# Patch embedding with 16 products instead of 18 per image, all in the phase of the row maxima

**Profile.** How to read it: one execution, slowest core, us unless ns; L and a number is a source line. 1 busy time by engine, 2 the same in 40 slices (tenths; PEclk the granted TensorE clock), 3 DMA queues, 4 the chain that set the end, 5 groups by cost and what they waited for, 6 DMA issues and landing times. The chain is left out here.

```text
span 2871.0 us, 73949 instructions
## 1 busy us (share of the span) xinstructions
PE 2629.1 (92%) x25846; PEld 1932.8 (67%) x25846; DVE 1725.2 (60%) x7896; ACT 1536.1 (54%) x3185; POOL 959.3 (33%) x1827
## 2 busy tenths in 40 slices
PE   5799999999999999999999999999999998699965
PEld 4577777777777777777777777777777775355532
DVE  5366666666666666666666666666666665211133
ACT  1466666666666666666666666666666654111100
POOL 4244344443443344334433333443333332000000
PEclk8799999999999999999999999999999997799988
DMA  4333333333333333333333333333333321699989
GB/s 106 86 98 101 99 98 99 100 100 100 99 99 97 99 99 100 99 99 99 99 100 98 98 99 94 100 100 97 96 99 99 100 82 40 210 314 318 297 249 286
DMA packets 380049, 355.56 MB, mean 124 GB/s; under 512 B 37820, under 2 KB 345021, under 8 KB 379678
## 3 DMA queue, kind: packets, MB, share of 16 engines
q1 hardware_dynamic: 342310, 292.68, 36.5%
q10 hardware_dynamic: 37368, 58.15, 6.5%
HBM read 194.45 MB, written 40.30 MB: 82 GB/s over the span
## 5 line engine op out<-in xcount | busy, mean ns | idle before, releaser
L1006 DVE CUSTOM_DVE_ANT_0 ps<-ps,late 128x325 f32<-128x325 f32 (+2 forms) x2304 | 748.4, 397 | 7.9 <-PE ps L484 4.0
L731 ACT ACTIVATE prob<-ps 128x590 f32<-128x590 f32 x768 | 493.1, 660 | 144.7 <-PE ps L510 140.3
L441 PE MATMUL ps<-window_w,xp 108*98 108x193 f32 x2304 | 501.2, 336 | 0.6 <-DVE window_w L963 0.6
L484 PE MATMUL ps<-kst,qst 99*128 99x325 bf16 (+2 forms) x2304 | 330.6, 253 | 38.7 <-DVE negmax L1006 31.4
L441 PEld LDWEIGHTS ps<-window_w,xp 108*98 108x98 f32 x2304 | 337.3, 166 | 4.3 <-issue 1.7
L484 PEld LDWEIGHTS ps<-kst,qst 99*128 99x128 bf16 (+1 forms) x2304 | 199.5, 106 | 184.4 <-DVE negmax L1006 136.7
L1006 DVE DVE_READ_ACCUMULATOR2_ANT negmax<- 128x1 f32 (+1 forms) x2304 | 320.9, 139 | 0.0
L525 PE MATMUL ps<-prob,vaug 128*32 128x324 f32 (+2 forms) x4608 | 286.2, 340 | 0.0
L684 PE MATMUL ps<-xt,wqk 97*128 97x324 f32 (+1 forms) x768 | 251.6, 451 | 1.7 <-ACT xt L731 1.7
L1198 POOL TENSOR_TENSOR rot<-by 128x324 f32<-128x324 f32 x64 | 56.2, 878 | 560.9 <-DVE by L1105 560.9
L731 ACT ACTIVATE xp<-xw 108x1764 f32<-108x1764 f32 x64 | 221.2, 3456 | 0.0
(11 more groups left out here) (227 smaller groups left out, 5808.8 us busy)
## 6 DMA issues: line engine op xcount, KB each, us to landing
xw<-in_x_dram SPq DMA_DIRECT2D x384, 189.0 KB
qst<-part SPq DMA_DIRECT2D x768, 60.8 KB
w<-in_L_ffn_fc_weight_dram ACTq DMA_DIRECT2D x32, 1152.0 KB, 10.4
kst<-part SPq DMA_DIRECT2D x384, 81.0 KB
w<-in_L_ffn_fc_weight_dram SPq DMA_DIRECT2D x32, 768.0 KB, 8.2
h_held<-h_new SPq DMA_DIRECT2D x64, 288.0 KB, 3.7
kst<-part SPq DMA_DIRECT2D x768, 20.2 KB
w<-in_L_ffn_fc_weight_dram SPq DMA_DIRECT2D x64, 192.0 KB, 10.3
```

The source lines that it names most:

```text
L441: mm = pe.matmul(ps[0:TILE, BK7, half * (D + 1):(half + 1) * (D + 1)], xp[:, q, TILE * half:TILE * (half + 1)], window_w[:, q, :], start=( ...
L484: mm = pe.matmul(ps[0:nq, bk, col:col + keys], qst[i][0:MAX_ROW, h, q0:q0 + nq], kst[i][0:MAX_ROW, h, 0:keys], start=True, stop=True)
L731: return nc.scalar.activation(out_, in_, f, **kw)
L1006: last = dve.tensor_tensor_reduce(out=ps[0:nq, bk, col:col + keys], in0=ps[0:nq, bk, col:col + keys], in1=late[0:nq, gone:gone + keys], sc ...
```

**Timings so far.**

- time, median of 3 runs: 2869.64 us (2865.58 to 2873.95)
- profiled execution: 2872.74 us, span 2871.0 us
- TensorE busy: 2629.1 us, 92%
- VectorE busy: 1725.2 us, 60%
- ScalarE busy: 1536.1 us, 54%
- GpSimd busy: 959.3 us, 33%
- stretch 600 to 2200 us: steps in it: 44, so 36.4 us a step
- copies of `yraw` on ScalarE, one: 437 ns, three a step
- copy of `xp` on ScalarE: 3459 ns, one a step
- square `xsq` on ScalarE: 1674 ns, one a step

**Task.**

```python
# x: (64, 3, 224, 224), txt: (64, 128, 192), all float32
xs = concat([x] + [x shifted by one pixel left, right, up, down], axis=1)      # 15 channels
t = the 14 x 14 patches of 16 x 16 pixels, flattened to 16*16*15 = 3840 values
h = ((t - mean(t)) * rsqrt(var(t) + 1e-5) * ln_gamma + ln_beta) @ W + b         # (64, 196, 192)
h = concat([h, txt], axis=1)                                                  # 324 tokens an image
h = h + attention(layernorm(h))        # 12 heads of 16, rotary, causal, one sink a head, fp32 results
h = h + soft_moe(layernorm(h))         # 64 slots; dispatch and combine softmax; one expert a slot
```

**Modification.** The two outermost columns of the 18 (one on each side) no longer have a position of their own. The 16 inner columns are 8 positions for each of the two copies on 108 partitions. The two outer columns matter only for the 16 inner rows x 3 channels, 96 values for a patch, and these are laid on 12 further partitions x 8 positions. So one product has 120 partitions, and there are 8 x 2 = 16 products and 8 strips. GpSimd takes the outer columns out of the image tile (`sides`), and two transfers on SyncE's queue place them in `xp`; the weights are placed in the same way, once.

The places are changed with it. All 16 products stand in the first loop of the heads, none in the second. The strips stand behind head 5 in one piece, the small sums of squares behind head 0 of the second loop instead of head 4, and VectorE's copy of the statistics before its softmax work. The products with the values for four heads stand together again (behind heads 5 and 9 and behind the loop). The three copies of their sums, `heads_out`, go from ScalarE to VectorE. ScalarE's exponentials of the dispatch weights stand behind head 1 instead of ahead of head 0. The copy of the image into `xp` is in two parts, with the copy of `yt` between them.

```diff
-EMBED_AT = [0, 5, 1, 0, 2, 0, 0, 0, 1, 0, 0, 4,
-            1, 1, 1, 1, 1, 0, 0, 0, 0, 0, 0, 0]
+EMBED_AT = [0, 1, 1, 4, 1, 0, 1, 0, 0, 3, 0, 5,
+            0, 0, 0, 0, 0, 0, 0, 0, 0, 0, 0, 0]
...
-                xp = tmp("xp", [2 * ROWS, WIN2, PATCHES])
+                xp = tmp("xp", [DEEP, WIN, PATCHES])
+                sides = tmp("sides", [INNER, 2, PATCHES])
...
@@ SyncE @@
+                    def place_sides(b):
+
+                        sides_ready.wait(sp, b)
+                        embed_mm.wait(sp, b - 1)
+                        sq_ready.wait(sp, b - 1)
+                        sides_in.wait(sp, b - 1)
+                        for copy in range(2):
+                            row = 2 * ROWS + EDGES // 2 * copy
+                            sp.dma_start(xp[row:row + EDGES // 2], sides[copy:INNER:2, copy]).then_inc(sides_in.sem, 16)
...
                             sp.dma_start(cscr[g, q % 2, :, q // 2], comb[:]).then_inc(c_out.sem, 16)
+                        if has(b + 3):
+                            place_sides(b + 3)
...
@@ TensorE @@
                         if n == 0:
                             xp_ready.wait(pe, b)
+                            sides_in.wait(pe, b)
                             h1_ready.wait(pe, b - 3)
...
-                            if front and h in (5, 6):
-                                square_strips(b + 2, range(4) if h == 5 else range(4, WIN2))
+                            if front and h == 5:
+                                square_strips(b + 2)
...
-                            if front and h == 4:
+                            if front and h == 0:
                                 square_sums(b + 2)
...
-                            if att and h in (5, 6, 7, 9, 10, 11):
-                                values(b, i, h // 4 - 1, (h - 1) % 4)
+                            if att and h in (5, 9):
+                                values(b, i, h // 4 - 1)
...
@@ ScalarE @@
-                        if moe:
-
-                            dmax_ready.wait(act, b - 1)
-                            fn(dexp[:], ps[0:NS, BK6, 0:T], ACT.Exp, bias=dmax[:, 0:1],
-                               accum_out=dsum[:, 0:1]).then_inc(de_ready.sem, 1)
...
+                            if moe and h == 1:
+                                dmax_ready.wait(act, b - 1)
+                                fn(dexp[:], ps[0:NS, BK6, 0:T], ACT.Exp, bias=dmax[:, 0:1],
+                                   accum_out=dsum[:, 0:1]).then_inc(de_ready.sem, 1)
...
-                            if att and h in (7, 11):
-                                heads_out(b, h // 4 - 1)
...
-                        if att:
-                            heads_out(b, 2)
                         if has(b + 3):
                             x_in.wait(act, b + 3)
                             embed_mm.wait(act, b + 2)
-                            fn(xp[:].rearrange("p w n -> p n w"), xw_cols, ACT.Copy).then_inc(xp_ready.sem, 1)
+                            pixels(0)
                         if att:
                             yt_mm.wait(act, b)
                             fn(yt[0:HALF, 0], ps[0:HALF, BK6, 0:T], ACT.Copy)
                             fn(yt[0:HALF, 1], ps[0:HALF, BK4, 0:T], ACT.Copy).then_inc(yt_ready.sem, 1)
                         if has(b + 3):
+                            pixels(1).then_inc(xp_ready.sem, 1)
                             strips_mm.wait(act, b + 2)
+                            sides_in.wait(act, b + 3)
...
+                    def pixels(part):
+
+                        q = slice(WIN // 2 * part, WIN // 2 * (part + 1))
+                        return fn(xp[0:2 * ROWS, q].rearrange("p w n -> p n w"), xw_cols[:, :, q.start + 1:q.stop + 1], ACT.Copy)
...
@@ VectorE: the statistics behind mt[1], and heads_out @@
+                    def heads_out(b, g):
+
+                        pv_mm.wait(dve, b, g + 1)
+                        if g == 0:
+                            yr_mm.wait(dve, b - 1)
+                        dve.tensor_copy(yraw[:, g, :], ps[:, BK6, 0:T]).then_inc(pv_ready.sem, 1)
...
@@ GpSimd @@
+                        if has(b + 3):
+
+                            x_in.wait(pool, b + 3)
+                            sides_in.wait(pool, b + 2)
+                            pool.tensor_copy(sides[:].rearrange("p k n -> p n k"), xw_cols[0:INNER, :, 0:WIN + 2:WIN + 1]
+                                             ).then_inc(sides_ready.sem, 1)
```

More of the change, by code:

```diff
@@ L43 @@
 WIN2 = 9
+INNER = 2 * C * PATCH
+EDGES = INNER // 8
+WIN = PATCH // 2
+DEEP = 2 * ROWS + EDGES
 EPS = 1e-5
@@ L179, in early_fusion_kernel @@
                 LEAD = 5 * C
-                TAPS = 11 * LEAD
-                EDGE = [1, 0, 2, 1, 1]
+                TAPS = 10 * LEAD
+                FROM = [0, 1, -1, 0, 0]
                 MOVED = [0, 0, 0, 1, 2]
@@ L287, in load_shift @@
                     lo, hi, dr = {3: (0, PATCH - 1, 1), 4: (1, PATCH, -1)}.get(n, (0, PATCH, 0))
-                    for copy, k, q0, nq in ((0, EDGE[n], 0, WIN2 - EDGE[n]), (1, 0, WIN2 - EDGE[n], PATCH - WIN2 + EDGE[n])):
+                    first = max(0, -FROM[n])
+                    for copy, k, q0, nq in ((0, first, first + FROM[n], WIN - first),
+                                            (1, 0, WIN + FROM[n], WIN - max(0, FROM[n]))):
                         rows = spread[n][copy:2 * ROWS:2]
@@ L299, in load_taps @@
                 def load_taps(engine, dst, src, signal):
-                    n = TAPS - 2 * LEAD - 2
-                    for copy, j, first in ((0, 2 * LEAD, 0), (1, 0, 7 * LEAD)):
+                    n = TAPS - LEAD - 2
+                    for copy, j, first in ((0, LEAD, 0), (1, 0, (WIN - 1) * LEAD)):
                         for v, (lo, hi, dr) in enumerate(((0, PATCH, 0), (0, PATCH - 1, 1), (1, PATCH, -1))):
@@ L320, in tap, with side_rows @@
                 def tap(t, n, q):
-                    j = LEAD * (q - EDGE[n] + 2) + C * n
+                    j = LEAD * (q + FROM[n] + 1) + C * n
                     return t[:, MOVED[n], j:j + 1]
+                def side_rows(v, copy, width):
+                    at = LEAD * (PATCH - 1) * copy + C * (copy + 1)
+                    return bass.AP(v.tensor, v.offset + width * at, [[width * RUN, PATCH], [width, C], [1, width]])
                 def run(step, engine):
@@ L346, in load_image @@
                         top = C * PATCH
-                        for copy, c0, w0, wn_ in ((0, 1, 0, 216), (1, 0, 8, 216)):
+                        for copy, c0, w0, wn_ in ((0, 1, 0, 216), (1, 1, 8, 216)):
                             rows = xw[copy:2 * ROWS:2]
@@ L375, in prepare, with place_side_weights @@
                             load_shift(sp, n)
+                        for copy in range(2):
+                            sp.dma_start(side_raw[copy:INNER:2], side_rows(W, copy, D)).then_inc(side_raw_in, 16)
+                            for k, v in enumerate((gamma, beta)):
+                                sp.dma_start(side_taps[copy:INNER:2, k:k + 1], side_rows(v, copy, 1)).then_inc(side_taps_in, 16)
                         sp.wait_ge(image_cleared, 1)
+                    def place_side_weights():
+                        sp.wait_ge(side_done, 1)
+                        for copy in range(2):
+                            row = 2 * ROWS + EDGES // 2 * copy
+                            sp.dma_start(window_w[row:row + EDGES // 2], side_w[copy:INNER:2]).then_inc(side_placed, 16)
                     def place_rows():
@@ L390, in step @@
                             load_image(b + 3)
+                        if b == -3:
+                            place_side_weights()
                         if b == -2:
@@ L510, in scores_t, with values @@
                         pe.matmul(ps[:, bank + 1, c2:EXPC], k2, q[:, d2:T], start=True, stop=True).then_inc(st_mm.sem, 1)
[L512 to L529, removed]
+                    def values(b, i, g):
+                        exp_ready.wait(pe, b, 4 * g + 4)
+                        if g == 0:
+                            v_ready.wait(pe, b)
+                            de_ready.wait(pe, b - 1)
+                        else:
+                            pv_ready.wait(pe, b, g)
+                        for k, (_, nk, q0) in enumerate(KTILES):
+                            col = sum(T - KTILES[n][2] for n in range(k))
+                            for s in range(4):
+                                h = 4 * g + s
+                                mm = pe.matmul(ps[STRIP * s:STRIP * (s + 1), BK6, q0:T], vaug[i][0:nk, k, h, :],
+                                               prob[0:nk, h % 8, col:col + T - q0], start=(k == 0), stop=(k == 2),
+                                               skip_group_check=True)
+                        mm.then_inc(pv_mm.sem, 1)
                     def token_values(b, tiles):
@@ L566, in prepare @@
                             pe.wait_ge(w_in[n], 16 * W_PIECES[n])
-                            for q in range(WIN2):
```

(49 more changed lines are left out.)

77 lines of the change are left out of this document (37 added, 40 removed).

**Forecast.** TensorE was taken to bound the step: 1.1 (second loop) + 0.2 (`yt` copy) - 0.2 (first loop) = 1.1 us a step, 70 us over 64 steps, giving 2800 us, range 2755 to 2855 us.

**Effect.** About level: a run takes 0.42% more time than it did.

| | before | changed |
|---|---|---|
| time, median of 20 runs | 2871.58 us (2865.58 to 2876.52) | 2884.54 us (2870.94 to 2905.13) |
| ratio | | 1.0042, 95% interval 1.003 to 1.0055 |
| profiled execution | 2872.74 us, span 2871.0 us | 2870.94 us, span 2869.1 us |
| mean granted TensorE clock of it | 0.965 | 0.957 |

The profiled execution of the changed kernel is the fastest of its 20. The others have a lower granted clock: the slowest, 2905.13 us, has 0.944. The range of the changed kernel is 34 us wide, that of the kernel before 11 us. So the trace shows the changed kernel at its best, where it equals the kernel before. The median execution has 0.952 in place of 0.957. An estimate from these clocks: 0.005 of 2870 us is 29 us more at half clock, worth 14 us, and the median is 13.6 us above the traced one.

What follows compares the result with a forecast made beforehand.

Steps and rivals of the forecast that it cites:

- That TensorE sets the step, so that what is taken from it is gained: Between 600 and 2200 us: TensorE, busy 1538 of 1600 us, bounds the 36.4 us step nearly everywhere; the change is priced on it.
- That the two new transfers and the copies moved to VectorE lie beside the path: Across the step: the two more transfers and the copies given to VectorE were priced at no time.
- That the first loop takes three more products for 0.2 us: First loop: 1.1 us of added products fits into 2.0 us of waiting for VectorE, apart from perhaps 0.2 us.
- The rival named in the prediction, lumps that starve VectorE: First loop: lumps of four and five products starve VectorE; with late `heads_out`, 0.6 us a step more, 2908 us; slower: 0.09.
- The other half of that rival: `heads_out` on VectorE waits behind statistics and dispatch work, holding the values' PSUM bank; within the same 0.6 us, chance 0.09.
- That the second loop gives 1.1 us: Second loop: five products leave, 1.8 us, but gates come closer, so only 1.1 us a step is gained.
- the gate at head 6: Second loop, head 6: TensorE's wait for the transfer of the maxima, 0.7 us a step, was to stay.
- The 0.2 us that the earlier copy of `yt` was to give: Behind the second loop: copying `yt` earlier was to gain about 0.2 us a step.

Runs made afterwards that it cites:

- the last run: Changed kernel with outer columns copied and placed early and the text load issued after the first 5 of 15 transfers of the first part: 2810.79 us, ratio 0.9781.

**Why the prediction was wrong.**

The main cause of the measured outcome is that VectorE's normalised tokens (`xhat`) came no earlier than before, so that TensorE waited for them and in some steps lost its clock behind the wait. Two things held `xhat`: the load of the text tokens, late in SyncE's queue of transfers, and GpSimd's new copy of the outer image columns, which ran beside `xhat` and slowed it. With the text load issued 7 us earlier, and nothing else altered, the changed kernel took 2825.1 us instead of 2884.5 us (the copy, which follows, then also ended before `xhat` began); with the copy alone moved earlier 2849.0 us. With the text load, the copy and the two new transfers of the columns all early it took 2810.8 us, 2.2% less than the kernel before.

**That TensorE sets the step, so that what is taken from it is gained.** This was the step that failed. TensorE was busy 96% of the phase, but it came to the transposes of the normalised tokens (`xhat`) with only some 0.9 us to spare: `xhat` ended 26.5 us into a step and the transposes began at 27.4 us. `xhat` hangs on the text load, which stands behind 28 other transfers of its step in SyncE's queue and was issued 20.5 us into the step before and 20.65 us after; so `xhat` started at 25.5 us in both kernels, and beside the copy it ended at 27.0 us. Without waiting TensorE would now have come to the transposes at 26.1 us (15.3 + 9.5 us for the loops, 1.28 us for the MoE products). The change shortened TensorE's way there by more than the spare, and the rest became waiting: 0.8 us more a step, of which the slower `xhat` is 0.5 us. The trace before had the sign, a wait of 19.5 us in 20 of 44 steps for the text. SyncE's queue stood idle for 4.6 us a step at its end; that slack says nothing of a transfer in the middle.

**That the two new transfers and the copies moved to VectorE lie beside the path.** Half wrong, and here a term was put at nothing. GpSimd's copy of the columns, which feeds the transfers, had no term either. The three copies moved from ScalarE to VectorE did lie beside it: with text load, copy and transfers early, the transposes began 1.28 us after the MoE products, no wait between. The outer columns did not. Their transfers were issued 32.8 us into the step, at the end of the queue; ScalarE's square waited for them, and GpSimd's subtraction behind it slid from 0.6 to 2.7 us and ran beside VectorE's `z`, which went from 0.408 to 0.529 us an operation. GpSimd's copy of the columns ran beside `xhat`, which went from 0.377 to 0.545 us. Moving the copy alone brought `xhat` to 0.375 us; moving copy and transfers also brought `z` back to 0.407 us, but the kernel, at 2852.5 us, was no faster than with the copy alone moved. The late transfers cost time only once the text comes early: then moving copy and transfers took the first loop from 16.0 to 14.8 us and the kernel from 2825 to 2811 us.

**That the first loop takes three more products for 0.2 us.** It grew by 0.7 us, but not by the products: with the outer columns early it took 14.77 us against 14.61 us before, with all 16 in it. The term was right and another, the one above, lay on top of it. The rival named in the prediction, lumps that starve VectorE, is refuted by the same number. With five products and the statistics back in their old places the kernel took 2885.7 us, as with none. The other half of that rival, the moved sums of the heads behind VectorE's other work, is answered by the 1.28 us above.

**That the second loop gives 1.1 us because the gate at head 6 stays.** It gave 2.0 us. The wait for the transfer of the maxima nearly vanished, 29.9 to 1.9 us over the stretch, and the transfer was issued 17.9 us into the step instead of 18.4. What took the wait away was not isolated: with five products back in the second loop it was 31.2 us again, though the dispatch exponential stood where the change has it. Too small a gain was forecast here; it would have made the result better. The 0.2 us that the earlier copy of `yt` was to give did not come: from the first transpose to the next step's first score both kernels take 8.89 us.

**The clock.** The prediction had no term for it: the kernel before shows 1.00 throughout the phase. In the changed kernel the granted clock fell to 1.2 GHz fifteen times between 150 and 2330 us. Fourteen falls came at the MoE products and the transposes of `xhat`, behind gaps of TensorE whose longest was 0.8 to 1.4 us, and one in the first loop behind a gap of 1.7 us. Steps touched by a fall took 38.1 us, others 35.9 us. The steps without a fall are 0.56 us shorter than before; the others use that up, about 0.5 us of it by the clock (an estimate: half of the 51 us at half clock, over 50 steps). Over the 20 executions a lower granted clock goes with a longer time, from 0.957 at 2871 us to 0.944 at 2905 us. Filling the gap with repeated products did not end the falls, so their price was not isolated by a run. The Trainium skill, page "TensorE: Matmul & The Clock Gate", section "What's actually happening", says that the clock of the array has these two levels and follows how busy it has lately been; the trace agrees, with 0.51 behind the gap and 1.00 after it.

**Where the forecast gain is.** 2800 us was forecast; with text load, copy and transfers early 2811 us was measured. There the next limit shows: TensorE waits 50 us over 46 steps for keys that SyncE issues late in its round, and behind these waits the clock falls again, in 18 of 50 steps.

**What to carry to other kernels.**

When the busiest engine is shortened, list what its next waits hang on and when each comes, counted from the head of the step, and compare that with the new arrival; a transfer in the middle of a queue that issues one after the other comes no earlier than all those ahead of it, however idle the queue is at its end. Put the transfer that a later chain needs ahead of bulk ones, and never a new one at the end by habit. Look also at what the new work of a side engine will run beside. A gap of a microsecond on TensorE can cost twice, once as waiting and once as clock, so a gain below the gaps that it opens may come out as a loss.

**What the runs showed of the hardware.**

- Gaps of about 1 us on a TensorE that is otherwise busy nearly all the time were followed by a stretch at half clock in some steps and not in others: 14 of 50 steps in one trace, 51 us in all, none before the change. With the text load, the copy and the transfers early the gaps moved to the head of the step, 1.5 to 2.3 us long, and the falls with them. The stretch from the first transpose of `xhat` to the projections took 1.84 us in steps without a fall and 3.25 us in those with one (medians).
- Two of VectorE's operations were held by a GpSimd operation that had begun before them. In the changed kernel `xhat`'s first operation of a step began beside GpSimd's copy in 62 of 64 steps; it ended 0.11 to 0.12 us after the copy's end in every one of them and took 0.93 us (median), while the other two took 0.37 us as before. The mean of the three went from 0.377 to 0.545 us; that of `z`, with two inputs in SBUF, from 0.408 to 0.529 us, and its slow operations ended 0.21 to 0.22 us after GpSimd's subtraction. With GpSimd's work moved, both returned. The Trainium skill, page "SBUF — State Buffer", section "SBUF: two separate sides", says that GpSimd shares a pair of ports with VectorE operations that have two inputs in SBUF or run in a two-port mode, and that whichever starts first keeps the pair for its whole instruction. The ends above agree, but not every GpSimd operation holds VectorE: in the run with copy and transfers early 111 `z` operations lay wholly inside GpSimd's power on `alpha`, and none took over 0.412 us. Whether `xhat`, with one such input, runs in a two-port mode no run here shows.
- Most transfers cost SyncE's queue 0.35 to 0.8 us to issue here, and size does not order them: 0.68 us for 20 KB of keys, 0.38 us for 96 KB of text. The 47 issues of a step come to 31 us, and in the last run, with a step of 35.46 us, the queue waited for the residual only 1.5 us a step while TensorE waited for its keys.
